# U multiplied by z in whole 128-row products, squares made later, and norms, feed-forward additions and gate additions moved to the vector engine

## The chip, the cores and the metric
One core of one Trainium2 chip. The metric is the device time of one launch in microseconds; before the change three runs took 841.88 (840.86 to 842.37) at the median.

## The reference, cut to what matters
The input x is 8 batches of 1024 tokens of 256 numbers. Three layers are added to it one after the other, each on the layer-normed value (mean and variance over the 256, no learned scale):

```
x = x + 0.5 * ffn(norm(x))          # phase A
x = x + attn(norm(x))               # phases B and C
x = x + 0.5 * ffn(norm(x))          # phase D

ffn(n):   h = n @ (tern(w_fc) * scale^2)^T + gate * (n @ v^T @ fast_b^T @ u^T)    # 1024 wide
          r = max(h, 0);  out = (r*r) @ (tern(w_proj) * scale^2)^T                # 256 wide
attn(n):  hid = tanh(n @ W1^T + b1);  s = hid . w2 + b2;  e = exp(s - max s)
          ctx = cumsum(e * n) / cumsum(e);  out = tanh([ctx, n] @ Wc + bc)
```

The rank-16 part of the feed-forward, n @ v^T @ fast_b^T @ u^T, is the part that the change rewrites: z stands for n @ v^T @ fast_b^T, and U holds u^T.

## The kernel before
**Precision by halves.** TensorE multiplies in fp32r, and each factor that must be exact is split in a high and a low part: xh and xl are the parts of the turned norm, r2h and r2l those of the squared hidden tile. So the product with the ternary w_fc is four matmuls of 512 columns a tile (L1044: two halves of 128 features, each with xh and xl), and the one with w_proj is eight of 256 columns (L1063).

**Groups and tiles.** A group is half a batch, 512 tokens. There are 16 of phase A and 16 of phase D. Each has eight hidden tiles of 128 rows by 512 tokens, 256 tiles in all. For a tile "up" makes the hidden values in a PSUM bank (L1044 and L1052), "relu" scales and clips them into r (ScalarE, L704), "square" makes r2h, sq and r2l, and "down" three tiles later (LAG = 3) adds the product with w_proj to the accumulators acc. After a group's last tile "land" multiplies acc by proj_row into ffn (VectorE, L894), and "add" adds ffn to the tokens X (GpSimd, L632).

**U by z.** The step "z" makes z for a group in a bank (PE, L1034). ScalarE copies it to zh (L696); VectorE makes zt from it (L868), whose rows are laid out in two halves of 64 that hold the same products. The product with U is then made for two tiles at once at the end of every odd tile's "up": rows 0 to 63 of U and zt into the even tile's bank and rows 64 to 127 into the odd tile's. So the even tile's relu waits for the odd tile's up.

```
for m, there in enumerate((s.mate, s.bank)):
    rows, tile_cols = slice(m * P // 2, (m + 1) * P // 2), (s.j - 1 + m) * P
    nc.tensor.matmul(work[there][:, :], U[rows, tile_cols:tile_cols + P],
                     zt[n][rows, :], start=False, stop=True).then_inc(up_done, 1)
```

**Squares.** ScalarE squares r into r2h at once behind the relu, in the same step (L709). The full square sq is made by VectorE for even tiles (L877) and by ScalarE for odd ones (L714). VectorE subtracts: r2l = sq - r2h (L883). r has two buffers.

**Norm.** "stats" is bn_stats and bn_aggr on VectorE (L851, L857), then four small operations on GpSimd that end in shift (L615 to L625). "norm" is four ScalarE activations of 128x256 (L684), "turn" is eight transposes on PE (L1022), a copy of the high part on ScalarE (L691) and a subtraction for the low part on VectorE (L863). There are 48 of each: 16 halves of a batch in phases A, B and D.

**Attention.** "hidden" and "score" (phase B), then "peak", "crest", "exp", and for each of eight chunks "mix" (PE L1097, VectorE L947 and L949), then "total" (ScalarE L731, VectorE L955 and L956, PE L1104), "spread" (ScalarE L738), "base" (GpSimd adds the offset to Y, L636) and "pool": VectorE L973, the tanh on ScalarE L743, and an addition of it to X on GpSimd (L642).

**Order.** Every engine runs the same list of steps, made by all_steps() from the table SLOTS, which is written out by hand. A slot is a tile number inside a part: "first" for the batch 0, "full" for each of five batches, "last" for the last two. A part of "full" spans 32 slots and carries phase A of one batch, B and C of the one before it and D of the one before that. Each engine skips the steps that it has no work in, and takes the others strictly in this order; semaphores are the only other order. Work banks are three PSUM banks used in turn by up, z, hidden, crest and total; a step waits until the use three before it has been read (claim). Stores of phase D are issued by SyncE (SP) after "add" (L589).

## Time and profile before

| | |
|---|---|
| median of three runs | 841.88 us (840.86 to 842.37) |
| the profiled execution's own time | 839.67 us |
| its span in the trace | 837.9 us |
| busy: PE, weight loads (PEld) | 792.1 us, 646.5 us |
| busy: VectorE (DVE), ScalarE (ACT), GpSimd (POOL) | 663.2 us, 609.0 us, 290.0 us |
| mean granted clock of TensorE, of full speed | 0.994 |

The span is the part in which instructions of the program run; 1.8 us of the execution lie around it. Busy is the time in which at least one instruction of the engine runs. Matmuls overlap one another in their pipeline, so what one costs is read from the distance between two starts and not from its length.

### The profile page before, as it was taken

The page shows a single profiled execution, that of the slowest core. Times are in us where ns is not written, and L with a number is a line of the kernel's source. Part 1 is how long each engine was busy: PE and PEld are TensorE (multiplying, and loading weights), DVE is VectorE, ACT ScalarE, POOL GpSimd, SP SyncE. Part 2 cuts the span into 40 slices and gives each one's busy share as a digit, 9 for nine tenths or more (in the row PEclk, how much of TensorE's full clock was granted, in tenths as well). Part 3 has the DMA queues.
Part 4 walks back from the last instruction along what each step waited for, and adds up shares of the span by engine and source line. Part 5 has one row for each costly group of instructions (what it writes and reads, how often), then busy time and mean ns, then how long its engine had stood idle before and what let it go on. Part 6 is the DMA issues. An engine that isn't in the chain of part 4 may idle for free.

```text
span 837.9 us, 13710 instructions
## 1 busy us (share of the span) xinstructions
PE 792.1 (95%) x4700; PEld 646.5 (77%) x4700; DVE 663.2 (79%) x1458; ACT 609.0 (73%) x1083; POOL 290.0 (35%) x329
## 2 busy tenths in 40 slices
PE   3999998999899999999999998999989999999996
PEld 2788787888788877888778887888877888777775
DVE  6678777995898859987788867889589878977854
ACT  6878576876787667886688866886679776766774
POOL 1123223440632406323154413524162532532512
PEclk9999999999999999999999999999999999999999
DMA  7210000000010000200002000020000000000001
GB/s 238 74 51 1 1 2 1 1 2 1 26 46 31 1 0 27 77 1 1 0 27 76 1 2 1 26 76 2 1 26 2 26 1 1 26 26 1 26 25 51
DMA packets 8612, 21.00 MB, mean 25 GB/s; under 512 B 2256, under 2 KB 3936, under 8 KB 8544
## 3 DMA queue, kind: packets, MB, share of 16 engines
q1 hardware_dynamic: 8016, 19.62, 6.8%
q8 instruction: 37, 0.61, 0.3%
q10 hardware_dynamic: 528, 0.52, 0.2%
q14 instruction: 31, 0.25, 0.1%
HBM read 11.75 MB, written 8.39 MB: 24 GB/s over the span
## 4 chain that ended last, share of the span: by engine, by line
PE 71%; DVE 14%; issue 6%; ACT 6%; POOL 1%; DMA 1%; SPq 0%; DVEq 0%; POOLq 0%; ACTq 0%
PE bank L1063 22%; PE bank L1044 21%; PE bank L1097 11%; PE bank L1052 5%; PE bank L1082 5%; PE bank L1022 4%; PE bank L1034 3%; DVE sq L877 3%; DVE bn L851 3%; DVE r2l L883 2%; ACT r L704 2%; DVE fc_in L973 1%; DVE ffn L894 1%; ACT r2h L709 1%; ACT xn L684 1%
## 5 line engine op out<-in xcount | busy, mean ns | idle before, releaser
L1063 PE MATMUL bank<-projT,r2h 128*128 128x256 f32 x1024 | 263.5, 291 | 11.2 <-DVE r2l L883 7.4
L704 ACT ACTIVATE r<-bank,fc_scale 128x512 f32<-128x512 f32 x256 | 173.8, 679 | 133.1 <-PE bank L1052 133.0
L1063 PE MATMUL bank<-projT,r2l 128*128 128x256 f32 x1024 | 253.9, 281 | 0.0
L883 DVE TENSOR_TENSOR r2l<-sq,r2h 128x512 fp32r<-128x512 f32 x256 | 195.1, 776 | 35.4 <-ACT sq L714 20.6
L1063 PEld LDWEIGHTS bank<-projT,r2h 128*128 128x128 f32 x1024 | 193.4, 189 | 34.2 <-issue 14.3
L1044 PE MATMUL bank<-xh,fcT 128*128 128x512 f32 x512 | 204.4, 399 | 1.6 <-ACT r L704 1.6
L1044 PE MATMUL bank<-xl,fcT 128*128 128x512 f32 x512 | 202.6, 396 | 0.0
L1063 PEld LDWEIGHTS bank<-projT,r2l 128*128 128x128 f32 x1024 | 193.6, 189 | 6.4
L709 ACT ACTIVATE r2h<-r 128x512 fp32r<-128x512 f32 x256 | 162.0, 633 | 24.1 <-ACT r L704 1.1
L877 DVE TENSOR_TENSOR sq<-r 128x512 f32<-128x512 f32 x128 | 104.7, 818 | 42.7 <-ACT r L704 42.2
L632 POOL TENSOR_TENSOR X<-X,ffn 128x512 f32<-128x512 f32 x64 | 88.5, 1404 | 112.4 <-DVE ffn L894 112.4
L1044 PEld LDWEIGHTS bank<-xh,fcT 128*128 128x128 f32 x512 | 96.6, 189 | 14.9 <-ACT r L704 2.4
L1044 PEld LDWEIGHTS bank<-xl,fcT 128*128 128x128 f32 x512 | 96.4, 188 | 12.6
L684 ACT ACTIVATE xn<-X,shift,rstd 128x256 f32<-128x256 f32 x192 | 99.4, 589 | 7.6 <-POOL shift L625 7.5
L636 POOL TENSOR_TENSOR Y<-Y,offset 128x512 f32<-128x512 f32 x32 | 44.7, 1401 | 140.5 <-ACT offset L738 140.5
L642 POOL TENSOR_TENSOR X<-X,fc_in 128x512 f32<-128x512 f32 x32 | 44.7, 1402 | 125.4 <-ACT fc_in L743 125.4
L714 ACT ACTIVATE sq<-r 128x512 f32<-128x512 f32 x128 | 78.8, 615 | 0.0
L615 POOL TENSOR_SCALAR var_eps<-moments 128x4 f32<-128x4 f32 x48 | 19.9, 414 | 153.9 <-DVE moments L857 153.1
L851 DVE BATCH_NORM_STATS2 bn<-X 128x6 f32<-128x256 f32 x192 | 67.0, 411 | 2.4 <-DMA X<-in_L_attn_x_dram 1.2
L1052 PE MATMUL bank<-zt,U 64*128 64x512 f32 x256 | 64.4, 500 | 0.4 <-DVE zt L868 0.4
L1052 PEld LDWEIGHTS bank<-zt,U 64*128 64x128 f32 x256 | 23.9, 184 | 47.7 <-issue 46.9
L622 POOL TENSOR_TENSOR rstd<-var_eps,exponent 128x4 f32<-128x4 f32 x48 | 55.9, 1164 | 4.0
(123 smaller groups left out, 1133.2 us busy)
## 6 DMA issues: line engine op xcount, KB each, us to landing
X<-in_L_attn_x_dram SPq DMA_DIRECT2D x16, 512.0 KB, 5.8
out_dram<-X SPq DMA_DIRECT2D x16, 512.0 KB, 2.6
proj_in<-in_L_ffn_w_proj_dram SPq DMA_DIRECT2D x1, 1024.0 KB, 8.5
fc_in<-in_L_ffn_w_fc_dram ACTq DMA_DIRECT2D x1, 512.0 KB, 5.5
fc_in<-in_L_ffn_w_fc_dram SPq DMA_DIRECT2D x1, 512.0 KB, 4.7
X<-in_L_attn_Wc_dram SPq DMA_DIRECT2D x1, 512.0 KB, 3.7
W_in<-in_L_attn_W_dram SPq DMA_DIRECT2D x1, 256.0 KB, 8.7
b1b<-in_L_attn_b_dram SPq DMA_DIRECT2D x1, 128.0 KB, 8.2
```

The source lines that it names most:

```text
L632: nc.gpsimd.tensor_tensor(here, here, ffn[h][:, :, :], ALU.add).then_inc(added, 1)
L684: last = nc.scalar.activation(xn[q % 2][:, c, :], src[:, c, :], ACT.Identity, scale=rstd[q % 2][:, c:c + 1], bias=shift[q % 2][:, c:c + 1])
L704: nc.scalar.activation(r[t % 2][:, :], work[s.bank][:, :], ACT.Relu, scale=fc_scale[:, s.j:s.j + 1]).then_inc(relu_done, 1)
L709: nc.scalar.activation(r2h[t % 4][:, :], r[t % 2][:, :], ACT.Square)\
L714: nc.scalar.activation(sq[t % 2][:, :], r[t % 2][:, :], ACT.Square)\
L851: last = nc.vector.bn_stats(bn[:, c, :], src[:, c, :])
L877: nc.vector.tensor_tensor(sq[0][:, :], r[0][:, :], r[0][:, :], ALU.mult).then_inc(sq_done, 1)
L883: nc.vector.tensor_tensor(r2l[t % 4][:, :], sq[t % 2][:, :], r2h[t % 4][:, :].bitcast(F32), ALU.subtract)\
L1044: nc.tensor.matmul(work[s.bank][:, :], fcT[:, k, cols], x_half[n][:, k, :], start=(k == 0 and x_half is xh), stop=False)
L1052: nc.tensor.matmul(work[there][:, :], U[rows, tile_cols:tile_cols + P], zt[n][rows, :], start=False, stop=True).then_inc(up_done, 1)
L1063: last = nc.tensor.matmul(acc[c // 2][:, (c % 2) * D:(c % 2 + 1) * D], half[t % 4][:, c * P:(c + 1) * P], projT[:, s.j, :], start=(s.j == ...
L1097: last = nc.tensor.matmul(mix_bank[:, :], t[:, k, cols], w[:, k, :], start=((t, w, k) == products[0]), stop=((t, w, k) == products[-1]))
```

## The change
- "up" ends for every tile with one product of all 128 rows of U and zt, 256 in all, in place of 128 pairs of 64 rows. It waits for zt at the first tile of a group, no longer at the second. V and u_nat are laid out anew for it: V's output rows hold both parts of v twice, in rows 0 to 63 and again in 64 to 127, u's parts alternate. ScalarE copies z into zt itself, and VectorE makes the low part in rows 64 to 127 in place.
- Each tile's relu comes 0.2 slot after its up, and r has three buffers. "square" is a step of its own 1.3 slots after the up, and ScalarE makes both r2h and sq for all tiles in it. VectorE only subtracts.
- "norm" is four tensor_scalar on VectorE, with rstd and shift as per-partition scalars.
- "add" is gone as a step: "land" on VectorE makes both products into ffn and then both additions to X. SyncE stores after "land".
- The addition of the tanh to X is a step "gate" on VectorE, placed a little behind its "pool". GpSimd keeps the offset's additions ("base") and the small operations of "stats".
- The table SLOTS is written anew for this work: all steps keep their number, many their neighbourhood, and all their slots move a little. In "full", for example, the total stands at 25.1 (it was 26.4) with mix 7 at 24.1 (25.4); in "first" mix 7 stays at 33.7 and the total comes at 34.1 (34.7).

The diff without the tables:

```diff
-UP, DOWN = 0.0, 0.6
-RELU, SQUARE, RELU_ODD, SQUARE_ODD = 1.0, 1.3, 0.2, 0.65
+UP, RELU, SQUARE, DOWN = 0.0, 0.2, 1.3, 0.6
...
-        at.setdefault(s + (RELU, RELU_ODD)[j % 2], []).insert(0, Step("relu", **about))
-        at.setdefault(s + (SQUARE, SQUARE_ODD)[j % 2], []).append(Step("square", **about))
+        at.setdefault(s + RELU, []).append(Step("relu", **about))
+        at.setdefault(s + SQUARE, []).append(Step("square", **about))
...
-        r = [sb(f"r{n}", [P, G]) for n in range(2)]
+        r = [sb(f"r{n}", [P, G]) for n in range(3)]
...
# GpSimd
-                    elif s.name == "add":
-                        g = s.group
-                        for h in range(2):
-                            wait(pool, landed, 2 * g + h + 1)
-                            here = tokens(s)[:, 2 * h:2 * h + 2, :]
-                            nc.gpsimd.tensor_tensor(here, here, ffn[h][:, :, :], ALU.add).then_inc(added, 1)
...
-                    elif s.name == "pool":
-                        half, c = s.c // GC, s.c % GC
-                        wait(pool, gate_done, s.number + 1)
-                        here = X[s.batch % XN][half][:, c:c + 2, :]
-                        nc.gpsimd.tensor_tensor(here, here, th[s.number % 2], ALU.add).then_inc(x2_ready, 1)
# ScalarE
-                    elif s.name == "norm":
...
-                            last = nc.scalar.activation(xn[q % 2][:, c, :], src[:, c, :], ACT.Identity,
-                                                        scale=rstd[q % 2][:, c:c + 1],
-                                                        bias=shift[q % 2][:, c:c + 1])
...
-                        wait(act, zl_done, s.group)
-                        nc.scalar.activation(zh[:, :], work[s.bank][:, :], ACT.Copy)\
+                        nc.scalar.activation(zt[s.group % 2][:, :], work[s.bank][:, :], ACT.Copy)\
                             .then_inc(zh_done, 1)
                     elif s.name == "relu":
                         t = s.tile
                         wait(act, up_done, t + 1)
-                        if s.j % 2 == 0 and (t >= 2):
-
-                            wait(act, sq_done, s.evens)
-                        nc.scalar.activation(r[t % 2][:, :], work[s.bank][:, :], ACT.Relu,
+                        wait(act, sq_done, t - 2)
+                        nc.scalar.activation(r[t % 3][:, :], work[s.bank][:, :], ACT.Relu,
                                              scale=fc_scale[:, s.j:s.j + 1]).then_inc(relu_done, 1)
...
+                    elif s.name == "square":
+                        t = s.tile
                         wait(act, relu_done, t + 1)
...
+                        nc.scalar.activation(r2h[t % R2][:, :], r[t % 3][:, :], ACT.Square).then_inc(r2h_done, 1)
+                        wait(act, r2l_done, t - 1)
+                        nc.scalar.activation(sq[t % 2][:, :], r[t % 3][:, :], ACT.Square).then_inc(sq_done, 1)
# VectorE
+                    elif s.name == "norm":
+                        q, src = s.prep, tokens(s)
+                        wait(dve, shift_done, q + 1)
+                        if q >= 2:
+                            wait(dve, turned, 2 * (q - 1))
+                        for c in range(GC):
+                            last = nc.vector.tensor_scalar(xn[q % 2][:, c, :], src[:, c, :], rstd[q % 2][:, c:c + 1],
+                                                           shift[q % 2][:, c:c + 1], ALU.mult, ALU.add)
+                        last.then_inc(xn_ready, 1)
...
                     elif s.name == "z":
+                        low = zt[s.group % 2][P // 2:P, :]
                         wait(dve, zh_done, s.group + 1)
...
+                        nc.vector.tensor_tensor(low, work[s.bank][P // 2:P, :], low.bitcast(F32), ALU.subtract)\
+                            .then_inc(zl_done, 1)
                     elif s.name == "square":
                         t = s.tile
...
+                        wait(dve, r2h_done, t + 1)
+                        wait(dve, sq_done, t + 1)
+                        nc.vector.tensor_tensor(r2l[t % R2][:, :], sq[t % 2][:, :], r2h[t % R2][:, :].bitcast(F32),
+                                                ALU.subtract).then_inc(r2l_done, 1)
                     elif s.name == "land":
...
-                            if g >= 1:
-                                wait(dve, added, 2 * g + h - 1)
...
+                        for h in range(2):
+                            wait(dve, landed, 2 * g + h + 1)
+                            here = tokens(s)[:, 2 * h:2 * h + 2, :]
+                            nc.vector.tensor_tensor(here, here, ffn[h][:, :, :], ALU.add).then_inc(added, 1)
...
+                    elif s.name == "gate":
+                        half, c = s.c // GC, s.c % GC
+                        wait(dve, gate_done, s.number + 1)
+                        here = X[s.batch % XN][half][:, c:c + 2, :]
+                        nc.vector.tensor_tensor(here, here, th[s.number % 2], ALU.add).then_inc(x2_ready, 1)
# TensorE
-                        if s.j % 2:
-
-                            if s.j == 1:
-                                wait(pe, zl_done, s.group + 1)
-                            for m, there in enumerate((s.mate, s.bank)):
-                                rows, tile_cols = slice(m * P // 2, (m + 1) * P // 2), (s.j - 1 + m) * P
-                                nc.tensor.matmul(work[there][:, :], U[rows, tile_cols:tile_cols + P],
-                                                 zt[n][rows, :], start=False, stop=True).then_inc(up_done, 1)
+                        if s.j == 0:
+                            wait(pe, zl_done, s.group + 1)
+                        nc.tensor.matmul(work[s.bank][:, :], U[:, cols], zt[n][:, :], start=False, stop=True)\
+                            .then_inc(up_done, 1)
```

## Rows read from the trace of the kernel before

**Rows 1.** The page, busy time and the chain that ended last by engine

```profile
PE 792.1 (95%) x4700; PEld 646.5 (77%) x4700; DVE 663.2 (79%) x1458; ACT 609.0 (73%) x1083; POOL 290.0 (35%) x329
...
PE 71%; DVE 14%; issue 6%; ACT 6%; POOL 1%; DMA 1%; SPq 0%; DVEq 0%; POOLq 0%; ACTq 0%
```

**Rows 2.** Who waited for whom: us in total, times, longest us

```profile
PEld bank L1052 <- issue: 46.9, 127, 0.5
...
PE bank L1104 <- DVE yl L956: 8.1, 6, 3.1
...
PE bank L1063 <- DVE r2l L883: 7.4, 8, 1.2
...
PE bank L1063 <- DVE ffn L894: 3.7, 3, 3.0
```

**Rows 3.** Timeline of TensorE: start us, length us, operation, tiles

```profile
821.34 0.40 PE L1044 MATMUL bank<-xl,fcT 128*128 128x512 f32 x1
821.66 0.50 PE L1052 MATMUL bank<-zt,U 64*128 64x512 f32 x2
822.09 0.39 PE L1063 MATMUL bank<-projT,r2h 128*128 128x256 f32 x1
822.31 0.28 PE L1063 MATMUL bank<-projT,r2l 128*128 128x256 f32 x1
...
823.14 0.39 PE L1044 MATMUL bank<-xh,fcT 128*128 128x512 f32 x1
...
824.08 0.28 PE L1063 MATMUL bank<-projT,r2h 128*128 128x256 f32 x1
```

**Rows 4.** Groups by form: busy us, mean ns of one, idle before, releasers

```profile
L883 DVE TENSOR_TENSOR r2l<-sq,r2h 128x512 fp32r<-128x512 f32 x256 | 195.1, 776 | 35.4 <-ACT sq L714 20.6 <-ACT r2h L709 1.6
...
L877 DVE TENSOR_TENSOR sq<-r 128x512 f32<-128x512 f32 x128 | 104.7, 818 | 42.7 <-ACT r L704 42.2
L684 ACT ACTIVATE xn<-X,shift,rstd 128x256 f32<-128x256 f32 x192 | 99.4, 589 | 7.6 <-POOL shift L625 7.5
...
L632 POOL TENSOR_TENSOR X<-X,ffn 128x512 f32<-128x512 f32 x64 | 88.5, 1404 | 112.4 <-DVE ffn L894 112.4
L714 ACT ACTIVATE sq<-r 128x512 f32<-128x512 f32 x128 | 78.8, 615 | 0.0
...
L642 POOL TENSOR_TENSOR X<-X,fc_in 128x512 f32<-128x512 f32 x32 | 44.7, 1402 | 125.4 <-ACT fc_in L743 125.4
L636 POOL TENSOR_TENSOR Y<-Y,offset 128x512 f32<-128x512 f32 x32 | 44.7, 1401 | 140.5 <-ACT offset L738 140.5
...
L943 DVE TENSOR_SCALAR Y<-bank,e_in 128x256 f32<-128x256 f32 x8 | 3.8, 481 | 0.0
...
L921 DVE TENSOR_SCALAR crests<-ident,row_max 128x128 f32<-128x128 f32 x8 | 2.3, 288 | 0.8
```

**Rows 5.** Line L906 alone: ns min/median/max of one, first and last start

```profile
L906 DVE TENSOR_SCALAR s_all<-s_dot,b2b x16: 229/231/1369, 87.6 to 727.9; 128x4 f32<-128x4 f32 x16
```

**Rows 6.** Timeline of VectorE and GpSimd inside one batch, some lines between left out

```profile
318.04 1.31 DVE L877 TENSOR_TENSOR sq<-r 128x512 f32<-128x512 f32 x1
...
318.75 1.72 POOL L636 TENSOR_TENSOR Y<-Y,offset 128x512 f32<-128x512 f32 x1
```

**Rows 7.** Busy time in stretches: A whole batch, then its two halves

```profile
310.60:410.30 99.70, 96.80 (x582) 79.10 (x581) 80.93 (x178) 74.19 (x133) 35.34 (x40) 1.00 0.07 22
...
316.40:365.20 48.80, 47.18 (x299) 39.15 (x299) 43.19 (x98) 41.10 (x73) 23.05 (x26) 1.00 0.13 44
365.20:415.90 50.70, 49.71 (x286) 40.05 (x285) 37.63 (x80) 32.89 (x61) 12.28 (x14) 1.00 0.00 1
```

**Rows 8.** Timeline of the end: the last feed-forward product, addition, store

```profile
829.85 0.69 DVE L883 TENSOR_TENSOR r2l<-sq,r2h 128x512 fp32r<-128x512 f32 x1 [1.06 <-ACT sq L714]
...
831.38 1.29 DVE L894 TENSOR_TENSOR ffn<-bank,proj_row 128x512 f32<-128x512 f32 x2 [0.84 <-PE bank L1063]
832.15 2.48 POOL L632 TENSOR_TENSOR X<-X,ffn 128x512 f32<-128x512 f32 x2 [11.53 <-DVE ffn L894]
```

More of the change, by code:

```diff
@@ L10 @@
 AX_X = mybir.AxisListType.X
-AX_XY = mybir.AxisListType.XY
 P = 128
@@ L141 @@
[L141 to L145 removed]
+        7.1: [("stats", "D", 0, 0)],
+        8.4: [("hidden", "B", 1, 1, 0), ("hidden", "B", 1, 1, 1)],
+        9.1: [("score", "B", 1, 1)],
+        9.7: [("norm", "D", 0, 0)],
+        10.1: [("peak", "B", 1, 0)],
+        11.4: [("crest", "B", 1, 0), ("turn", "D", 0, 0)],
+        12.7: [("exp", "C", 1, 0)],
@@ new lines @@
+        20.4: [("norm", "B", 2, 1)],
+        20.7: [("mix", "C", 1, 7)],
+        21.1: [("total", "C", 1, 0)],
+        21.4: [("spread", "C", 1, 0), ("turn", "B", 2, 1), ("base", "C", 1, 0)],
+        22.1: [("base", "C", 1, 1)],
+        22.7: [("pool", "C", 1, 0), ("hidden", "B", 2, 0, 0), ("z", "D", 0, 1), ("gate", "C", 1, 0)],
+        23.4: [("hidden", "B", 2, 0, 1), ("pool", "C", 1, 1)],
+        23.7: [("score", "B", 2, 0)],
+        24.1: [("gate", "C", 1, 1)],
+        24.4: [("stats", "D", 1, 0)],
@@ L343, in all_steps @@
                 out[-1].bank = [s for s in out if s.name == "total"][-1].bank
-            elif name in ("base", "pool"):
+            elif name in ("base", "pool", "gate"):
                 out.append(Step(name, c=2 * half, number=PAIRS * b + half, batch=b))
-            elif name == "add":
-                out.append(Step("add", kind=phase, half=half, group=group_number(*about), batch=b))
             else:
```

365 lines of the change are left out of this document (191 added, 174 removed), and 59 rows, old and new, of the table SLOTS.

## The prediction, made before the change was run

> **What bounds the kernel now.** I read the page first: TensorE is busy 95% of the span, and the chain that ended last lies on it for 71% and on VectorE for 14% [rows 1]. VectorE at 79% and ScalarE at 73% are near enough to matter in places, GpSimd at 35% is not. Then the waits: TensorE's longest visible waits for another engine are those for the low part yl before "total", for r2l before "down", and for ffn, which frees the accumulators (8.1, 7.4 and 3.7 us) [rows 2]. So the kernel is bound by what TensorE issues, and a part of the change is worth what it takes from, or gives to, TensorE's sequence. The longest of its rows is none of these: the weight loads of the U product waited 46.9 us in 127 cases, and not for another engine but for "issue" [rows 2]. That is read next, in TensorE's own timeline, by distances between starts. The last views are the groups by form, for durations, and the stretches of one batch, for how much room VectorE has.
>
> **U by z whole: TensorE.** Four 512-column matmuls of an "up" take 823.14 to 824.08, 0.235 us each, and seven 256-column ones of a "down" 822.31 to 823.14, 0.119 us each [rows 3]. Around a pair of 64-row products the starts go 821.34 (the last whole one), 821.66 (both of the pair), 822.09, 822.31 [rows 3]. From 821.34 to 822.31 are 0.97 us; without one 512-column matmul and one 256-column one that leaves 0.97 - 0.235 - 0.119 = 0.62 us for the pair. Both products run at once, but the array stands idle ahead of them, for the next one's weights, and once more in the step after it. Two whole 128-row products are of the same form as those of L1044, whose weights load behind the matmul before: 2 x 0.235 = 0.47 us. The gain is 0.15 us a pair, times 128 pairs = 19 us. Bounds: 15 us if the whole product still shows a small gap, 21 us if all of the idle time counted by the 46.9 us (0.37 us a load, less 0.235 us of streaming that comes back, and the slot behind it) is freed.
> The Trainium skill speaks against this edit. "TensorEngine Tiling (Array Packing)", Theoretical Speedup, promises up to twice the speed for products with 64 rows or fewer; its Key Properties say that a change of the tiling mode drains the engine. By the first rule alone a pair costs 0.235 us, and the edit would cost 0.235 x 128 = 30 us. The rows show both, products that start together and a stop on either side that costs more than the overlap gives.
>
> **Squares.** VectorE gives up 128 squares of 818 ns and ScalarE takes them at 615 ns [rows 4]: VectorE -105 us, ScalarE +79 us. The even tile's relu no longer waits for the odd tile's "up", so each r2l has more of its three tiles of lead. I cost this at nothing on the path: what hides it is ScalarE's room (74.2 of 99.7 us in a batch [rows 7]), and it needs little, since the norms leave it: 192 x 589 ns in a union of 99.4 us [rows 4]. ScalarE ends at 609 + 79 - 99 = 589 us.
>
> **Norms on VectorE.** 192 tensor_scalar of 128x256 from SBUF, a form that the trace does not have. Nearest rows: with one per-partition scalar 231 ns for 4 elements [rows 5] and 288 ns for 128 [rows 4], a slope of 0.46 ns an element, so about 0.35 us for 256. The upper end is 0.48 us, that of the form that reads PSUM [rows 4]; the lower is 0.29 us, the one with half the elements. I take 0.35: the source is in SBUF, as in the two rows of the slope. 192 x 0.35 = 67 us (56 to 92). More important than the sum: a norm stands in VectorE's queue now, waits there for GpSimd's shift, and holds up whatever r2l is behind it. Before it held up ScalarE, in 7.6 us [rows 4].
>
> **Additions on VectorE.** 64 for the feed-forward and 32 for the gate, at the price of its other 512-column operations with two SBUF sources: 0.69 us where GpSimd is quiet (829.85 [rows 8]). 96 x 0.69 = 66 us. On GpSimd they were 1.40 us each, 88.5 + 44.7 us [rows 4].
>
> **What GpSimd no longer blocks.** While GpSimd adds, a VectorE operation with two SBUF sources takes up to twice its time: a square 1.31 us beside GpSimd's additions [rows 6]. The mean of r2l is 776 ns and that of sq 818 ns [rows 4] against 0.69, so 256 x 0.087 + 128 x 0.13 = 39 us of VectorE's busy time are such waiting. GpSimd's long additions fall from 178 to 45 us, those of L636 alone [rows 4], so most of r2l's 22 us goes. I leave 8 us of blocking over all operations. The Trainium skill has it in "SBUF — State Buffer", on the port pair shared by VectorE and GpSimd, as an exclusive lock held for a whole instruction, which the square's row bears out. It adds that tensor_scalar in its two-port mode takes the lock too, which would leave a norm beside a "base" at up to 1.4 us more.
>
> **VectorE in sum.** In a batch: 80.9 us now; squares -16 x 0.82 = -13; blocking of r2l -2.8; norms 24 x 0.35 = +8.4; additions 12 x 0.69 = +8.3; so 82 us, of a batch that should take about 96.5. It is not the bound on average. It is nearly so in the half with four of the six norms, two of the four landings and two of the four gates: now 43.2 of 48.8 us [rows 7], then 43.2 - 6.6 (squares) - 2.5 (blocking) + 16 x 0.35 + 6 x 0.69 = 43.8 us, where TensorE has 47.2 - 8 x 0.15 = 46 us. In that half VectorE is 95% full, and every wait in its queue reaches TensorE sooner. The other half has 37.6 of 50.7 us [rows 7] and stays easy.
>
> **The waits of TensorE.** Going: the wait for ffn (3.7 us), since ffn no longer waits for GpSimd; most of the 7.4 us for r2l, which is late above all where GpSimd adds; of the 8.1 us before "total" some 3, since another "up" or "down" with its U product lies between it and the last mix in the "full" parts, while "first" puts it nearer to the mix. Together -12 us. Coming: waits in the full half, for an r2l behind a norm or a landing that is 2.6 us long now. Not shown by the trace; between 0 and 3.5 us a batch. I take 1.2 us over seven batches: +8 us. Late next after ffn and r2l is this r2l again, at another place.
>
> **The ends.** Behind the last "down" the chain is two products into ffn, two additions on GpSimd, the store: 831.38 to 834.63 [rows 8], 3.25 us. With VectorE it is 1.29 + 2 x 0.65 = 2.6 us. The last relu no longer stands behind a pair, another 0.3 us. Together -1 us. At the start the norm of the first half moves from ScalarE to VectorE and ahead of work that the first "turn" waits for, while the second norm no longer delays the first relu. I set both against each other at 0, plus or minus 1.5 us. The order in which SyncE issues its loads changes too; X's last first-phase load is late in it, and I take it as hidden by VectorE's work ahead of its bn_stats.
>
> **Sum.** -19 (pairs) -12 (waits going) +8 (waits coming) -1 (end) = -24 us. The profiled execution's own time is 839.7 us, which gives 816; the median of the runs is 2.2 us above it, which gives 818. The removed waits may be more and the new ones fewer, as the order was made for these costs; I forecast **816 us** for the median.
>
> **Rivals.**
> - *The waits mostly go.* VectorE runs without blocking and with lead, and the waits that come stay under 2 us. Then -19 - 16 + 1 - 1 = -35: 803 to 808 us. For it: GpSimd's long additions are what most r2l waits stand beside. Against: the half at 95%.
> - *Only one wait is put in the place of the other.* Three to four microseconds a batch come where 12 / 7 = 1.7 go; the pairs' gain is what is left or less: 822 to 838 us.
> - *VectorE becomes the bound, slower.* Mechanism: its queue is strict, and in the full half it stands at each norm for GpSimd's chain and at each gate for the tanh, with r2l behind. It decides from the point at which standing and work pass TensorE's 46 us there. If each of its four norms stands 1 us, each of its two gates 0.5 us, and a norm's instruction takes 0.48 us (16 x 0.13 = 2 us more), the half has 43.8 + 4 + 1 + 2 = 51 us and the other TensorE's 49.5, so 100.5 us a batch for 99.7. That is +4 us in the five full batches; the last part, which carries three batches' work in one and is fuller still, I put at +4 to +10: 846 to 856 us. For it: the places where stats and norm lie under one slot apart in the new "last" part. Against: most are 1.3 slots or more apart, which is 4 us at 99.7 / 32 = 3.1 us a slot.
> - *The whole product is dearer than two halves at once.* By the rule named above the sum becomes +30 in place of -19, so 860 to 870 us. Against: 0.62 us in the rows of every pair that I read, and 127 equal stops.
> - The change not doing what it says: nothing in the diff leaves the pairs in place.
>
> **Chances.** The forecast's case (808 to 822) 0.55, the waits mostly gone 0.17, waits in their place 0.14, VectorE the bound 0.11, the dear product 0.03. About 0.2% (1.7 us) is what a measurement of this kernel can tell from no change. Faster is the first three less a tip of the third: 0.85; within 0.2% 0.02; slower 0.13. The range from 801 to 835 holds the first two cases and most of the third, some 0.82.
>
> **What would show it.** In the profile after: the start of the U product 0.235 us behind the last xl and the next "down" 0.235 us behind it, and no "issue" row of 47 us; r2l's mean at 0.69 to 0.72 us. The norm's mean near 0.35 us. VectorE busy near 670 us, ScalarE near 589, GpSimd near 157. TensorE waiting for r2l a little in the full half, and not for ffn. The prediction is wrong if VectorE shows over 90% busy, if the U product's next start is over 0.3 us away, or if TensorE's waits for r2l add up to over 25 us.

## The result, and the profile after

| | before | changed |
|---|---|---|
| median of four runs | 841.37 us (840.75 to 842.37) | 829.45 us (826.57 to 831.09) |
| ratio, 95% interval | | 0.9854 (0.9823 to 0.9884) |
| the profiled execution's own time, its span | 839.67, 837.9 us | 831.09, 829.4 us |
| mean granted clock | 0.994 | 0.991 |

The change is worth 11.9 us. The forecast was 816 us, 24 below the profiled execution and 25 below the median, so less than half of the forecast gain came. The time lies in the stated range of 801 to 835 us and in the case of the rival "only one wait is put in the place of the other" (822 to 838 us).

Busy time and the chain that ended last, answering to [rows 1]:

```profile
PE 782.9 (94%) x4700; PEld 684.3 (83%) x4700; DVE 662.4 (80%) x1608; ACT 562.7 (68%) x1019; POOL 143.7 (17%) x233
...
PE 56%; DVE 24%; issue 8%; ACT 6%; POOL 3%; DMA 2%; SPq 1%; DVEq 0%; ACTq 0%; POOLq 0%
```

TensorE is still the busiest, but the chain lies on it for 56% in place of 71%, and on VectorE for 24% in place of 14%. The engines' loads came near to what was worked out (VectorE 662 for "near 670", ScalarE 563 for 589, GpSimd 144 for 157). A sum of busy time that is right says little of the time, as the next view shows.

The waits of TensorE for another engine (us in total, times, longest), those of loading the weights at the start left out, answering to [rows 2]:

```profile
PE bank L999 <- DVE xn L836: 10.8, 8, 1.9
...
PE bank L1036 <- DVE ffn L862: 4.2, 10, 1.3
PE bank L1063 <- DVE crests L893: 3.2, 6, 1.8
PE bank L1025 <- DVE zt L848: 2.7, 1, 2.7
PE bank L1077 <- DVE yl L928: 2.3, 3, 1.0
PE bank L1021 <- DVE hid L883: 1.4, 1, 1.4
PE bank L1036 <- DVE r2l L854: 1.3, 2, 0.7
```

The row of 46.9 us, weight loads of the pairs waiting for "issue", is gone, as forecast. So is most of the wait for yl (8.1 to 2.3) and for r2l (7.4 to 1.3). The wait for ffn did not go (3.7 to 4.2). New at the head is a wait that the prediction did not have: that of the "turn", TensorE's transposes, for xn, the normalized tokens. r2l, where the prediction looked for its 8 us, is last.

TensorE's timeline (start, length, operation), answering to [rows 3]:

```profile
38.13 0.39 PE L1021 MATMUL bank<-xl,fcT 128*128 128x512 f32 x1
38.36 0.40 PE L1025 MATMUL bank<-zt,U 128*128 128x512 f32 x1
38.59 0.28 PE L1036 MATMUL bank<-projT,r2h 128*128 128x256 f32 x1
38.71 0.28 PE L1036 MATMUL bank<-projT,r2l 128*128 128x256 f32 x1
```

The U product starts 0.23 us behind the last xl, the "down" 0.23 us behind it. There is no stop left on either side.

Groups by form (busy us, mean ns of one, idle before), answering to [rows 4]:

```profile
L854 DVE TENSOR_TENSOR r2l<-sq,r2h 128x512 fp32r<-128x512 f32 x256 | 180.0, 706 | 95.0 <-ACT sq L692 93.2
...
L836 DVE TENSOR_SCALAR xn<-X,rstd,shift 128x256 f32<-128x256 f32 x192 | 73.7, 447 | 4.3 <-POOL shift L628 3.7
...
L868 DVE TENSOR_TENSOR X<-X,ffn 128x512 f32<-128x512 f32 x64 | 41.1, 683 | 0.0
```

r2l fell from 776 to 706 ns, as forecast (690 to 720). The additions cost 683 ns for 690 forecast. The norm costs a mean of 447 ns for 350, but its spread is the point. By its line alone (ns min/median/max of one):

```profile
L836 DVE TENSOR_SCALAR xn<-X,rstd,shift x192: 397/408/1383, 18.2 to 788.3; 128x256 f32<-128x256 f32 x192
```

The longest takes 3.4 times the median. The timeline of VectorE, GpSimd and TensorE inside a full batch shows what it stands beside:

```profile
321.77 0.69 DVE L941 TENSOR_TENSOR X<-X,fc_in 128x512 f32<-128x512 f32 x1
...
322.48 1.30 POOL L633 TENSOR_TENSOR Y<-Y,offset 128x512 f32<-128x512 f32 x1
322.56 2.34 DVE L836 TENSOR_SCALAR xn<-X,rstd,shift 128x256 f32<-128x256 f32 x4
...
324.95 1.09 PE L999 MATMUL bank<-ident,xn 128*128 128x128 f32 x8 [1.50 <-DVE xn L836]
```

GpSimd begins its "base" addition at 322.48, 0.08 us ahead of the four norms. The four norms then take 2.34 us, where four that stand alone take 1.38 in e5 below. TensorE stands 1.50 us at its turn. This is so in each of the four full batches of the table below (waits of 1.49 to 1.50 us). In the whole trace 8 of the 192 norm instructions take over 1.2 us. The Trainium skill's rule in "SBUF — State Buffer", section Who interferes with whom (tensor_scalar in a two-port mode and GpSimd block each other for whole instructions), agrees with these lines.

Last the ends. The start, on three engines:

```profile
26.68 1.41 DVE L822 BATCH_NORM_STATS2 bn<-X 128x6 f32<-128x256 f32 x4 [2.66 <-DMA X<-in_L_attn_x_dram]
...
29.35 0.66 PE L1025 MATMUL bank<-zt,U 128*128 128x512 f32 x1 [2.73 <-DVE zt L848]
...
31.08 0.63 PE L1021 MATMUL bank<-xl,fcT 128*128 128x512 f32 x1
31.51 0.63 PE L1021 MATMUL bank<-xh,fcT 128*128 128x512 f32 x1
```

VectorE waits 2.66 us for X, the second half of batch 0, whose load the change puts behind two others. Its next work, the zt of the first U product, is late by this, and TensorE stands for 2.73 us. How long the load is waited for differs from execution to execution: with the same order of loads VectorE waited 2.52 us in e9 below, 1.47 in e5, 1.37 in e12, 1.32 in e14 and 0.90 in e6. Behind this wait its 512-column matmuls start 0.43 us apart for 0.23. The stretches with the granted clock (us, then busy time of PE, PEld, DVE, ACT, POOL, then the clock) show three such places, and there are others:

```profile
30.00:32.00 2.00, 2.00 (x9) 1.71 (x8) 1.14 (x4) 1.29 (x2) 0.65 (x2) 0.50 0.00 0
162.00:166.00 4.00, 4.00 (x21) 3.79 (x21) 4.00 (x9) 1.20 (x2) 0.00 (x0) 0.58 0.00 0
752.00:756.00 4.00, 4.00 (x20) 3.68 (x21) 2.81 (x7) 2.52 (x5) 0.00 (x0) 0.65 0.00 0
```

0.50 is 1.2 GHz. The two later ones are part at 1.2 and part at 2.4 GHz, and they lie behind an idle TensorE of 1.8 and 1.9 us. Idle times of this length do not always bring them: e6 has waits of 1.85 and 1.90 us at the same two places and a granted clock of 1.00 behind both. Not every execution of the changed kernel has them either: the one with mean clock 0.999 took 826.57 us, this one with 0.991 took 831.09.

The end, answering to [rows 8]:

```profile
824.73 1.28 DVE L868 TENSOR_TENSOR X<-X,ffn 128x512 f32<-128x512 f32 x2
826.04 0.33 SPq L592 DMA_DIRECT2D out_dram<-X  x1
```

From the last "up" to the end are 11.6 us for 12.9.

One table orders the rest. It takes the start of the first "up" matmul of tiles 0, 32, 64, 192 and 240 from each kernel's timeline; the columns are the distances. Tile 0 starts at 25.4 to 25.5 us in all of them. The kernels are those of the experiments below.

| us | tiles 0-32 | 32-64 | 64-192 | 192-240 | 240 to the end |
|---|---|---|---|---|---|
| before | 96.3 | 106.8 | 398.2 | 163.0 | 48.2 |
| changed | 93.9 | 105.3 | 390.1 | 167.2 | 47.4 |
| e1 (U whole in each tile's "up") | 94.2 | 106.0 | 386.6 | 170.0 | 45.2 |
| e7 (U whole, in pairs' place) | 94.8 | 105.7 | 390.9 | 161.9 | 47.4 |
| e5 (base on VectorE) | 92.2 | 102.7 | 386.7 | 159.9 | 47.4 |
| e3 (load earlier) | 90.7 | 105.4 | 390.0 | 167.1 | 47.4 |
| e8 (e3 and e5) | 90.7 | 102.7 | 386.7 | 159.8 | 47.4 |
| e14 (e5, idle GpSimd additions) | 92.0 | 106.2 | 394.8 | 167.7 | 47.4 |

A full batch (32 tiles) went from 99.5 to 97.4 us. The part from tile 192 to 240 is 4.2 us slower than before.

### The profile page after: what moved, and what is told of

The parts are those of the page before. It is cut to its first block, busy times and chain, and to the rows that moved or that the text cites. A ratio compares the mean times of both kernels' runs of the same rounds, so it can differ in the third digit from the quotient of the medians.

```text
span 829.4 us, 13733 instructions
## 1 busy us (share of the span) xinstructions
PE 782.9 (94%) x4700; PEld 684.3 (83%) x4700; DVE 662.4 (80%) x1608; ACT 562.7 (68%) x1019; POOL 143.7 (17%) x233
## 4 chain that ended last, share of the span: by engine, by line
PE 56%; DVE 24%; issue 8%; ACT 6%; POOL 3%; DMA 2%; SPq 1%; DVEq 0%; ACTq 0%; POOLq 0%
PE bank L1036 18%; PE bank L1021 17%; PE bank L1070 10%; DVE r2l L854 5%; PE bank L1025 4%; DVE bn L822 4%; DVE xn L836 3%; PE bank L999 2%; DVE fc_in L950 2%; PE bank L1011 2%; DMA X<-in_L_attn_x_dram 2%; ACT r2h L690 2%; DVE ffn L862 2%; ACT sq L692 2%; DVE hid L873 2%
## 5 line engine op out<-in xcount | busy, mean ns | idle before, releaser
L1036 PE MATMUL bank<-projT,r2l 128*128 128x256 f32 x1024 | 258.7, 284 | 0.0
L854 DVE TENSOR_TENSOR r2l<-sq,r2h 128x512 fp32r<-128x512 f32 x256 | 180.0, 706 | 95.0 <-ACT sq L692 93.2
L1036 PEld LDWEIGHTS bank<-projT,r2l 128*128 128x128 f32 x1024 | 196.6, 192 | 7.2
L692 ACT ACTIVATE sq<-r 128x512 f32<-128x512 f32 x256 | 160.3, 626 | 0.3 <-DVE r2l L854 0.3
L1021 PEld LDWEIGHTS bank<-xh,fcT 128*128 128x128 f32 x512 | 98.2, 192 | 13.7 <-DVE hid L883 1.6
L1021 PEld LDWEIGHTS bank<-xl,fcT 128*128 128x128 f32 x512 | 98.2, 192 | 13.3
L1025 PE MATMUL bank<-zt,U 128*128 128x512 f32 x256 | 101.5, 397 | 2.9 <-DVE zt L848 2.7
L836 DVE TENSOR_SCALAR xn<-X,rstd,shift 128x256 f32<-128x256 f32 x192 | 73.7, 447 | 4.3 <-POOL shift L628 3.7
L999 PE MATMUL bank<-ident,xn 128*128 128x128 f32 x384 | 51.5, 278 | 10.9 <-DVE xn L836 10.8
L1025 PEld LDWEIGHTS bank<-zt,U 128*128 128x128 f32 x256 | 48.5, 189 | 14.4 <-DVE zt L848 3.8
L999 PEld LDWEIGHTS bank<-ident,xn 128*128 128x128 f32 x384 | 44.5, 143 | 17.9 <-DVE xn L836 15.2
L720 ACT ACTIVATE fc_in<-fc_in 128x512 f32<-128x512 f32 x32 | 20.2, 632 | 57.5 <-DVE fc_in L950 57.5
```

The costliest lines, as they stand in the source:

```text
L692: nc.scalar.activation(sq[t % 2][:, :], r[t % 3][:, :], ACT.Square).then_inc(sq_done, 1)
L836: last = nc.vector.tensor_scalar(xn[q % 2][:, c, :], src[:, c, :], rstd[q % 2][:, c:c + 1], shift[q % 2][:, c:c + 1], ALU.mult, ALU.add)
L854: nc.vector.tensor_tensor(r2l[t % R2][:, :], sq[t % 2][:, :], r2h[t % R2][:, :].bitcast(F32), ALU.subtract).then_inc(r2l_done, 1)
L999: last = nc.tensor.transpose(turned_bank[k][:, c * P:(c + 1) * P], xn[q % 2][:, c, k * P:(k + 1) * P], ident[:, :])
L1021: nc.tensor.matmul(work[s.bank][:, :], fcT[:, k, cols], x_half[n][:, k, :], start=(k == 0 and x_half is xh), stop=False)
L1025: nc.tensor.matmul(work[s.bank][:, :], U[:, cols], zt[n][:, :], start=False, stop=True)\
```

## The experiments

Each ratio is against the kernel before, run beside it on the same chip; "saves" is that difference of medians. The median of the kernel before lay between 839.6 and 841.4 us from one set of runs to the next, so a difference of two "saves" and one of two medians can differ by up to 2 us, and both are given where it matters.

**e1 and e7: U by z whole, alone.** Both are the kernel before, with U and z laid out for whole products, ScalarE's and VectorE's squares and norms left. e1 puts the product into each tile's "up", e7 leaves it where the pair was:

```
e1: if s.j == 0: wait(pe, zl_done, s.group + 1)
    nc.tensor.matmul(work[s.bank][:, :], U[:, cols], zt[n][:, :], ...)
e7: for m, there in enumerate((s.mate, s.bank)):
-       nc.tensor.matmul(work[there][:, :], U[rows, tile_cols:tile_cols + P], zt[n][rows, :], ...)
+       nc.tensor.matmul(work[there][:, :], U[:, tile_cols:tile_cols + P], zt[n][:, :], ...)
```

> The kernel before with only the U product made whole (new layout of V, u_nat and zt; order, squares, norms and additions untouched). Theory A (the pairs' stops cost 0.62 us against 0.47): 16 to 21 us faster than before, 820 to 826 us, and the U product starts 0.235 us behind the last xl. If so, the rest of the change cost more than it gave, since the whole change is only 12 us faster. Theory B (the rest of the change gave something too, and the U product gave less than the rows promised): 5 to 10 us faster, 831 to 836 us. The even tile's relu can now start only as late as before, as its place in the order is unchanged, so no gain is expected from there.

829.91 us, ratio 0.9873 (0.986 to 0.9887): it saves 10.5 us. Half of the 19 is missing, and the waits name a part of it (us, times, longest):

```profile
PE bank L1040 <- DVE zt L861: 10.5, 9, 3.7
```

In this order the first tile of a group waits for the low part of z, which before only the odd tile needed. The table shows where the rest is lost. In the four full batches e1 took 386.6 us for 398.2: it saves 11.6 us there, more than the 10.4 that 64 pairs are worth at 0.163 us. In tiles 192 to 240 it took 170.0 us for 163.0, with waits for zt of 6.2 us where the kernel before has 0.4, and a granted clock of 0.97 for 0.99. e7 has no such wait:

> The kernel before with the U product whole for every tile, but both products of a pair of tiles still issued at the end of the odd tile's up, as the pair was. So zt is needed as late as before, and nothing but the form of the product differs. Theory A (the whole product is worth the 0.15 to 0.165 us a pair that the slots show; the run with it at every tile's end lost half of that by asking for zt a tile earlier, 10.5 us of waits for zt in its trace): 18 to 21 us faster than before, 820 to 823 us, L1052's successor waiting for zt as little as before. Theory B (the gain is given back elsewhere whatever the place, as TensorE runs up against the other engines): 8 to 12 us faster, about 830 us, the trace showing new waits for r2l or ffn.

828.13 us, ratio 0.9861 (0.9845 to 0.9878), saves 11.5. e7 is 8.1 us faster than e1 in tiles 192 to 240 and 4.3 us slower in the four full batches, perhaps because in e1 an even tile's product no longer stands behind the odd tile's "up"; that reason is not shown. TensorE's busy time fell from 792.1 to 778.0 us, 14.1, but the old waits stayed:

```profile
PE bank L1096 <- DVE yl L948: 7.8, 6, 3.1
...
PE bank L1055 <- DVE r2l L875: 7.3, 8, 1.2
...
PE bank L1055 <- DVE ffn L886: 4.1, 3, 3.3
...
PE bank L1036 <- ACT r L703: 2.2, 4, 0.6
```

A pair cost 0.63 us at the median of all 127 (0.094 ahead, 0.432 between, 0.105 behind), two whole products 0.466, so 21 us of slots were there to take. But what of all starts' distances is over the usual one by more than 60 ns rose by some 10 us (from about 51 to 60), in many short waits on the other engines. The product's own price was read well, and the net of it alone is 10.5 to 11.5 us. Two things follow. The whole price can be had with the product alone, as e1's full batches show, and is lost in one stretch of the order. And all the rest of the change, as it stands, adds only 0.4 to 1.4 us to it.

**e2: the products split again, the rest of the change kept.** U and z are laid out as in the kernel before, and each tile's "up" has one 64-row product:

```
-   nc.tensor.matmul(work[s.bank][:, :], U[:, cols], zt[n][:, :], ...)
+   nc.tensor.matmul(work[s.bank][:, :], U[0:P // 2, cols], zt[n][0:P // 2, :], ...)
```

> The changed kernel with the old layout, but one product of rows 0 to 63 for each tile in place of the whole one (the 64 rows hold all four partial products, so the sum is the same). It separates what makes a pair dear. Theory A (each switch between 64-row and 128-row products stops the array, whether one or two run): 0.62 us for each product against 0.235, 256 x 0.38 = 99 us slower than the changed kernel, about 925 us. Theory B (two products at once are what is slow): a single one costs 0.235 us, and the time stays at 829 us.

894.33 us, ratio 1.064 (1.062 to 1.0659), 65 us over the changed kernel. Its timeline:

```profile
400.92 0.40 PE L1032 MATMUL bank<-xl,fcT 128*128 128x512 f32 x1
401.25 0.50 PE L1036 MATMUL bank<-zt,U 64*128 64x512 f32 x1
401.68 0.39 PE L1047 MATMUL bank<-projT,r2h 128*128 128x256 f32 x1
401.90 0.28 PE L1047 MATMUL bank<-projT,r2l 128*128 128x256 f32 x1
```

0.33 us ahead of the product, 0.43 behind it and 0.22 behind the first "down": the same three distances as around a pair in [rows 3]. One product with 64 rows stops the array as two do. Its slots add to 0.98 us; those of a whole product and its neighbours to 0.23 + 0.23 + 0.12 = 0.58. That is 0.40 us for each of 256, 102 us, of which 65 reach the end; the waits that go under this cover are the difference. The rule of "TensorEngine Tiling (Array Packing)" in the Trainium skill, Key Properties, that a change of mode drains the engine, agrees with these distances; of "up to 2x" in its Theoretical Speedup a pair got nothing, as 0.63 us are more than the 0.466 of two whole ones.

**e4: the norms back on ScalarE**, at the changed kernel's places in the order.

```
-   nc.vector.tensor_scalar(xn[...], src[...], rstd[...], shift[...], ALU.mult, ALU.add)
+   nc.scalar.activation(xn[...], src[...], ACT.Identity, scale=rstd[...], bias=shift[...])
```

> The changed kernel with the norms back on ScalarE, in the same place of the order. Theory A (the norms on VectorE are blocked by GpSimd's additions, and eight turns waited 10.8 us in all for them): TensorE's waits for xn fall to under 4 us and the time by 5 to 8 us, to 821 to 824 us, since ScalarE has room (68% busy) and VectorE loses 74 us of work. Theory B (turns wait because stats, the shift and the norm stand too close to the turn, whatever engine makes the norm; ScalarE needs 2.1 us where VectorE needs 1.4): the waits stay or grow, time unchanged within 2 us or slower, relus now stand behind norms.

894.19 us, ratio 1.0633 (1.0618 to 1.0648), 65 us over the changed kernel. The theory that VectorE is the short engine and gains by giving up 74 us of norms fell. TensorE's waits, and ScalarE's own:

```profile
PE bank L1037 <- DVE ffn L863: 36.3, 25, 2.5
PEld bank L1037 <- DVE r2l L855: 35.7, 30, 2.7
...
ACT xn L676 <- POOL shift L628: 29.1, 15, 4.1
```

ScalarE's queue is strict. A norm in it stands up to 4.1 us for GpSimd's shift, and every relu and square stands behind. By this run, what the norms' move bought is room on ScalarE for all the squares. e4 changes engine alone and not the order laid out for it, so 65 us is not the price of ScalarE norms as such. A part of it is also the clock, 0.98 for 0.99.

**e3: X's second load ahead of the next batch's first**, as it had been.

```
-   1.4: [("load", "A", 1, 0)],
+   1.4: [("load", "A", 0, 1), ("load", "A", 1, 0)],
-   14.4: [("load", "A", 0, 1)],
```

> The changed kernel with one load of x moved: the second half of batch 0 is loaded ahead of batches 1 and 2 again, as in the kernel before. Theory A (the 2.66 us that VectorE waits for this load at 24 us hold up zt, then TensorE for 2.7 us, and the clock falls to 1.2 GHz behind that wait): 3 to 5 us faster than the changed kernel, 825 to 826 us, and no wait of L1025 for zt at the start. Theory B (the start has slack behind it, TensorE catches up): under 1 us.

826.34 us (825.03 to 827.93), ratio 0.9832 (0.9816 to 0.9847), saves 14.1 for the change's 11.9; by medians it is 3.1 us faster. The first 32 tiles took 90.7 us for 93.9, the wait for zt was gone, and every other stretch of the table stayed within 0.2 us. The load was not hidden. Of the 3.2 us some are the clock, which fell behind the wait: in e5, which waits 1.5 us for zt at clock 1.00, the same tiles took 92.2 us, 1.5 more than here.

**e5: "base" on VectorE.** It undoes what was left on GpSimd:

```
-   nc.gpsimd.tensor_tensor(here, here, offset..., ALU.add).then_inc(based, 1)
+   nc.vector.tensor_tensor(here, here, offset..., ALU.add).then_inc(based, 1)
```

> The changed kernel with the additions of the offset to Y on VectorE too, in the same place of the order. GpSimd keeps only its small operations. Theory A (the eight turns wait because GpSimd's 1.3 us additions hold the four norm instructions up, 2.3 to 3.2 us in place of 1.4): the norm's mean falls from 447 ns to about 410, TensorE's waits for xn from 10.8 us to under 3, and the time by 4 to 8 us, to 821 to 825 us, although VectorE gets 22 us of work more. Theory B (VectorE is so full there that its 22 us more make r2l, ffn and xn later): 829 to 836 us.

816.12 us (816.01 to 816.44), ratio 0.9716 (0.9701 to 0.973), saves 23.5: more than its own theory hoped for. VectorE takes on 32 additions and is busy 654.1 us for 662.4, as nothing holds it up. The norm's line, a full batch's norms in the timeline, and TensorE's waits:

```profile
L831 DVE TENSOR_SCALAR xn<-X,rstd,shift x192: 402/408/418, 18.2 to 773.4; 128x256 f32<-128x256 f32 x192
```

```profile
317.74 1.38 DVE L831 TENSOR_SCALAR xn<-X,rstd,shift 128x256 f32<-128x256 f32 x4
```

```profile
PE bank L999 <- DVE xn L831: 4.5, 8, 0.9
...
PE bank L1036 <- DVE ffn L857: 4.0, 9, 1.3
```

No norm takes over 418 ns, the four take 1.38 us everywhere, and the wait for xn falls from 10.8 to 4.5 us, that for crests from 3.2 to 0.5: together 9.0 us less. The granted clock was 0.998 to 1.0. Against the changed kernel it is 13.3 us by medians and 11.6 by what each saves.

**e6: the colliding "base" moved earlier** in the full batches, still on GpSimd.

```
+   28.2: [("base", "C", 1, 2)],
-   31.4: [("base", "C", 1, 2)],
```

> The changed kernel with one of GpSimd's additions in each of the five full batches moved from slot 31.4 to slot 28.2, ahead of the stats of the next phase B and so away from the norm behind them. No work changes its engine. Theory A: the wait of 1.5 us before that turn (at 227, 325, 422 and 520 us) falls to about 0.5 us or less, 4 to 5 us faster in all, about 825 us. Theory B (the addition blocks VectorE at its new place for as long): VectorE loses the same 1.3 us three slots earlier, and the turn waits on: within 1.5 us of 829.

825.9 us (824.61 to 828.12), ratio 0.9834 (0.9815 to 0.9853), saves 13.7. It looks like a small gain, but the full batches took 97.3 us for 97.4. The waits tell why:

```profile
PE bank L1036 <- DVE ffn L862: 8.0, 10, 1.3
PE bank L999 <- DVE xn L836: 7.1, 8, 1.9
```

The wait at the turn fell from 1.5 to 0.54 us a batch, that for ffn rose from 0.32 to 1.08. At its new place GpSimd's addition holds up other work: 3 norm instructions in place of 8 are held up, but r2l's mean rose from 706 to 722 ns, and ffn comes later. The difference in time lies in the start and in tiles 192 to 240, 164.5 us for 167.2, where both kernels issue the same; e6's profiled execution had clock 0.999. In tiles 224 to 240 alone the same waits gave 56.3 us at clock 1.00 and 58.1 with two places at 0.65. So about 2 us of the changed kernel's 167.2 are the clock.

**e9, e12, e10: other additions on GpSimd.** e9 is the changed kernel with the feed-forward's 64 additions back on GpSimd too, and VectorE's ffn again waiting for them; e12 is e5 with the gate's 32 there; e10 is the kernel before with only "base" on VectorE.

```
e9:  - nc.vector.tensor_tensor(here, here, ffn[h], ALU.add)
     + nc.gpsimd.tensor_tensor(here, here, ffn[h], ALU.add)
e12: - nc.vector.tensor_tensor(here, here, th[...], ALU.add)
     + nc.gpsimd.tensor_tensor(here, here, th[...], ALU.add)
e10: the edit of e5, in the kernel before
```

> The changed kernel with the feed-forward's additions back on GpSimd, in the land step, 64 of 1.4 us; everything else as changed. Theory A (GpSimd's long additions hold up VectorE's two-source operations and now the norms too): VectorE's busy time stays near 660 us though 41 us of additions leave it, the norm's mean rises above 500 ns, and the time goes up by 6 to 15 us over the changed kernel, to 835 to 845 us. Theory B (VectorE's own work is the limit, the additions are dear there): faster by 3 to 8 us, 821 to 826 us.

825.47 us, ratio 0.9822 (0.9806 to 0.9839), saves 14.4. The move of these additions to VectorE was no gain: it is 2.5 to 4 us better with them on GpSimd. Theory A fell, and its sign of norms above 500 ns with it.

> The changed kernel with the two kinds of additions exchanged: the gate's 32 on GpSimd again, the offset's 32 on VectorE. GpSimd's load is the same 45 us as in the changed kernel, only at other places. Theory A (what costs is a long GpSimd addition that falls on norms; the gate's fall elsewhere but near stats D and their norms): between the two, 818 to 826 us. Theory B (any 32 additions on GpSimd cost the same 13 us): 829 us. Theory C (VectorE's load is what matters and it has 22 us less than in the run with the offset's additions moved): 814 us or less.

830.56 us, ratio 0.9884 (0.9869 to 0.9899), 14 us over e5, with waits for xn of 10.9 us: these 32 additions on GpSimd cost what "base" costs. What they hold up shows in VectorE's lines. r2l is free (mean 685 ns, as in e5), while the norm's mean is 446 ns, with 8 of 192 held up for over 1 us, as many as in the changed kernel.

> The kernel before with nothing changed but the offset's additions, on VectorE at the same places. GpSimd keeps its other 96 additions. Theory A (what the move is worth depends on the norms standing on VectorE: a blocked norm holds up a turn, and that is what costs): 3 us faster to 1 us slower than the kernel before, as only a few r2l waits beside L636 go. Theory B (the move is worth the same in either kernel): 12 to 14 us faster, about 827 us.

841.88 us, ratio 1.0025 (1.0015 to 1.0035), 2.0 us slower than before. In the kernel before, with the norms on ScalarE, taking "base" off GpSimd brings nothing. That fits theory A, but this kernel differs in its order and its squares too, so the run alone does not single out the norms. The waits for r2l fell (7.4 to 4.9) and those for ffn rose (3.7 to 4.9).

**e14: the blocking by itself.** All of e5, with "base" on VectorE, and at base's old places GpSimd adds two constants into a spare tile that nobody reads.

```
+   wait(pool, offset_done, s.batch + 1)
+   nc.gpsimd.tensor_tensor(spare, ones_broadcast, tri_broadcast, ALU.add).then_inc(spared, 1)
```

> The kernel with the offset's additions on VectorE (816.1 us), plus, at the places where GpSimd had them, a GpSimd addition of two constant tiles of the same size into a spare tile that nobody reads. The result needs it nowhere; it can only hold up VectorE at the port and GpSimd's own small operations behind it. Theory A (blocking is what the 13 us were): as slow as the changed kernel or slower, 829 to 836 us, norm's mean 440 ns or more. Theory B (the 13 us were the later landing of the offset's sum, 1.4 against 0.7 us, on the way to the pool steps): about 816 us.

836.36 us, ratio 0.9941 (0.9926 to 0.9956), saves 5.1: 18 to 20 us slower than e5, at nearly the same clock (0.995 to 0.998). Nothing waits for these additions except the next work in GpSimd's queue. TensorE's waits, the norm's line, and the norms of the batch whose timeline stands above:

```profile
PE bank L1008 <- DVE xn L840: 13.2, 9, 3.3
```

```profile
L840 DVE TENSOR_SCALAR xn<-X,rstd,shift x192: 397/408/1386, 18.3 to 792.7; 128x256 f32<-128x256 f32 x192
```

```profile
323.20 2.32 DVE L840 TENSOR_SCALAR xn<-X,rstd,shift 128x256 f32<-128x256 f32 x4
```

VectorE is busy 683.1 us for 654.1 with the same instructions: 29 us of being held up by some 44 us of GpSimd's work, of which 18 to 20 reach the end. VectorE's own wait for GpSimd's shift is 3.6 us in both, which speaks against a late shift as the way.

**e8, e11, e13: the best version.** e8 is e3 and e5 together. e11 is e8 with one norm 4.75 slots earlier and one turn 0.55 later, to remove the rest of the wait for xn. e13 is e8 with e9's edit.

> The changed kernel with the load of batch 0's second half ahead again (3 us faster by itself) and the offset's additions on VectorE. If the two do not touch each other, the sum of both alone: 3 us below the run with only the additions moved, 818 to 822 us under theory A of that run. Under its theory B 826 to 833 us.

814.44 us (814.29 to 814.5), ratio 0.9695 (0.968 to 0.9709), saves 25.2: the best of all, and the two edits nearly add up. It beats the changed kernel by 15 us.

> The best run so far (the changed kernel with the load ahead and the offset's additions on VectorE, 814.4 us) with two moves of the order in the full batches: the norm of phase A's first half from slot 25.1 to 20.35, where VectorE has least to do, and the turn of phase B from 0.1 to 0.65. Theory A (what is left of the waits, 0.5 us before the turn and 0.3 us for ffn in each of five batches, is a matter of these two places): 2 to 5 us faster, 810 to 812.5 us. Theory B (the waits only move on, TensorE meets the same VectorE work elsewhere): within 1 us of 814.4.

816.43 us, ratio 0.9718 (0.9703 to 0.9732), 2 us over e8. The wait for xn fell to 2.3 us, and one for r2l of 1.14 us came in each full batch.

> The best run so far (the changed kernel with the load ahead and the offset's additions on VectorE, 814.4 us) with the feed-forward's 64 additions on GpSimd. In the changed kernel that move made it 4 us faster, against my expectation. Theory A (GpSimd's long additions cost where they fall on norms; the feed-forward's fall behind landings, where few norms stand, and VectorE gains 41 us of room): 810 to 814 us. Theory B (what they block now is no longer hidden behind the other blocking): slower, 817 to 824 us.

816.83 us, ratio 0.9709 (0.9695 to 0.9723), no gain over e8: 2.4 us slower by medians, 1.2 by the ratios. Norms were free (398/408/418 ns), as no feed-forward addition meets one, and VectorE had 642.3 us. Here it is r2l that is held up, 738 ns at the mean for 685, which is 13.6 us in 256. Beside e12 this tells what blocking costs: 14 us where it falls on norms and on the score step (7.2 and 5.1 us of VectorE's time against e5's means), 1 to 2 us where it falls mostly on r2l, although 64 additions do it and not 32. What e9 gained over the changed kernel, e13 does not gain over e8.

## Why the prediction missed

**The step that failed** is "What GpSimd no longer blocks", and with it "Coming" in the waits. It took the remaining blocking as 8 us of VectorE's busy time, off the path. It was about 30: VectorE is busy 662.4 us here and 654.1 in e5 with 32 additions of 0.69 us more, and e14 shows 29 us. The prediction had the norm "at up to 1.4 us more" beside a "base" as a possibility and never looked where in the new order a norm and a base meet. They meet once a batch, at a norm on which the next turn stands. The "8 us coming" were put at r2l in the full half, for VectorE being full. r2l waits 1.3 us in all, and the new wait is at the turn for xn, 10.8 us, with "one long VectorE instruction", not "a full engine", as its cause. That a single cheap GpSimd stream decides it is shown twice: without it (e5) the time is 816.12 us, with it doing nothing useful (e14) 836.36. Against the changed kernel it is 829.45 - 816.12 = 13.3 us, or 11.6 by what each saves. Of the 13.3 about 10 are held-up work (826.57 us was its run at clock 0.999, and e5 had 0.998 to 1.0 in every run) and about 3 the clock. By place, in the two profiled executions, whose spans are 15.0 us apart: 1.7 us in the first 32 tiles, 2.6 in the next, 3.4 in the four full batches and 7.3 in tiles 192 to 240. The 1.7 us are not the blocking, as the first "base" starts at 132.1 us, behind those tiles: there the load came earlier in e5, and the clock did not fall.

**The load.** "I take it as hidden by VectorE's work ahead of its bn_stats" was wrong. It showed as a wait of 2.66 us and 3.2 us in the first 32 tiles; by e5 and e8, both at clock 1.00 there, it is 1.5 us. The start was put at 0, plus or minus 1.5 us.

**The pairs** had the right mechanism and price: 0.62 us forecast, 0.63 at the median of all, no stop after. The term of -19 us was a slot price, and alone it gave -10.5 to -11.5 (e1, e7). It was not halved everywhere: e1 had all of it in the full batches (11.6 us for the 10.4 of 64 pairs) and lost 7.0 us in tiles 192 to 240, where it waited for zt.

**The waits going** held for yl (forecast 3 of 8.1, measured 5.8) and r2l (6.1 of 7.4). It failed for ffn, 3.7 us forecast to go, 4.2 measured: ffn now comes late from VectorE itself, for 0.3 us in each full batch and for 1.3 us at the longest.

**Sizes.** The norm was put at 0.35 us between 0.29 and 0.48 and took 0.408 undisturbed. VectorE's busy sum came near (662 for 670) by two errors that cancel: the blocking is some 22 us more than the 8, and all the rest 632 us where the forecast's sum leaves some 660. r2l's mean, the additions and the end (-1 forecast, -1.3 measured) held. ScalarE's 563 us for 589 are in part overlap: its activations now often start about 0.1 us before the one ahead ends, and the busy time counts that once.

**The sum.** -19 -12 +8 -1 = -24 us is what e5 reaches against the kernel before (-23.5), though with its terms shared otherwise: 11.5 of the 23.5 lie in the four full batches, where e1 has as much by the product alone, 8.2 in the first 64 tiles. The forecast worked out a kernel in which GpSimd's additions were free, and a full batch of 96.5 us: measured 96.6 in e5, 97.4 in the changed kernel. The rival that "one wait is put in the place of the other" had the right size, at 0.14, and not the place or the count: of waits over 0.15 us some 2.1 came in a full batch (xn 1.5, ffn 0.3, crests 0.2), not its 3 to 4, and the largest loss lies in tiles 192 to 240, which it does not name. That the time fell in its case is partly luck. The other two fell: VectorE did not become the bound, its 80% notwithstanding, and the product was not dearer (e2 shows the dear form).

**Open.** How e7's 10 us of short waits divide among the engines was not separated. e14 is 7 us above the changed kernel, with the same 32 places blocked and 22 us of additions more on VectorE; what these 7 us are made of was not taken apart. How the 14 us of e12 divide between norms and the score step was not separated either. Why the feed-forward's additions on GpSimd help where "base" is there (e9) and not where it is gone (e13) is not settled.

## What to carry to other kernels

When work stays on GpSimd beside a VectorE that has become tight, do not cost it by the sum of blocking: find each VectorE instruction that it overlaps in the new order, and follow the one on which TensorE waits next. Moving the last 32 additions, at half the duration, to the fuller engine was worth 11.6 to 13.3 us, as much as the removal of 127 stops in TensorE. Held-up time is not worth the same everywhere: 14 us on norms and score, 1 to 2 mostly on r2l. When a slot price times a count does not come out, compare stretch by stretch before calling the price wrong, as e1 had it in full in four batches and lost it in one place; and a load that is moved behind two others gets a row of its own in the sum, not the word "hidden".

## What the runs showed of the hardware

- A tensor_scalar of 128x256 with two per-partition scalars, source and target in SBUF, takes 408 ns; beside a 1.3 us GpSimd addition up to 1386 ns.
- A single product with 64 rows between whole ones costs as much of TensorE's time as a pair does (0.33, 0.43 and 0.22 us between starts).
- TensorE's granted clock fell to 1.2 GHz in places that lay behind idle times of only 1.8 to 2.7 us in the changed kernel, and did not fall behind idle times of 1.85 and 1.90 us in e6; executions of one kernel differ by 4.5 us with it. With the idle times shorter (e5, e8) the clock stayed at 0.998 to 1.0, and the runs of a kernel lay within 0.5 us.
